# A prologue rebuilt around batch 0 in a two-layer transformer kernel, with context's normalisation moved behind the first projection

**Trace summary.** One profiled execution on the slowest core, in us unless ns is written; L12 is line 12 of the kernel. 1 busy time (PEld: TensorE's weight loads), 2 busy tenths in 40 slices (PEclk: granted clock), 3 DMA queues, 4 the chain that ended last, 5 costly groups with the idle time before them and its releaser, 6 DMA issues.

```text
span 835.7 us, 16259 instructions
## 1 busy us (share of the span) xinstructions
PE 806.6 (97%) x6505; PEld 573.1 (69%) x6505; DVE 602.5 (72%) x1167; ACT 447.6 (54%) x759; POOL 209.7 (25%) x249
## 2 busy tenths in 40 slices
PE   2999999999999999899999999999999999999998
PEld 2765677678776666576787656677787655666787
DVE  4596797865857889966824788974766798899610
ACT  1517845863326566557264667667332576567631
POOL 5111313432212312222220212332421231233210
PEclk9999998999999999999999999999999999999999
DMA  9720003000000000001010000000000000000000
GB/s 302 271 103 2 2 5 110 6 26 26 1 26 26 2 1 2 8 2 34 15 37 1 14 2 5 5 10 2 1 0 1 1 2 2 1 2 2 1 26 25
DMA packets 17233, 23.11 MB, mean 28 GB/s; under 512 B 4115, under 2 KB 13312, under 8 KB 17160
## 3 DMA queue, kind: packets, MB, share of 16 engines
q1 hardware_dynamic: 15976, 21.99, 7.9%
q10 hardware_dynamic: 1184, 0.10, 0.1%
HBM read 19.95 MB, written 2.13 MB: 26 GB/s over the span
## 4 chain that ended last, share of the span: by engine, by line
PE 83%; DVE 10%; ACT 2%; issue 2%; POOL 1%; DMA 1%; SPq 0%; ACTq 0%; DVEq 0%; POOLq 0%
PE psum L1018 22%; PE psum L1171 13%; PE psum L1120 11%; PE psum L1150 9%; PE psum L1087 8%; PE psum L1160 6%; PE psum L1027 3%; PE psum L1010 3%; PE psum L1095 3%; PE psum L1106 2%; DVE xhat L759 2%; PE psum L1051 1%; PE psum L1059 1%; ACT probs L689 1%; DVE hT L860 1%
## 5 line engine op out<-in xcount | busy, mean ns | idle before, releaser
L689 ACT ACTIVATE probs<-psum 128x1024 f32<-128x1024 f32 (+1 forms) x192 | 187.7, 1021 | 91.7 <-PE psum L1120 90.5
L856 DVE TENSOR_REDUCE nmax<-psum 128x4 f32<-128x1024 f32 (+1 forms) x192 | 200.3, 1076 | 34.6 <-PE psum L1087 22.7
L1018 PE MATMUL psum<-xT,w_up 128*128 128x256 f32 x512 | 117.8, 382 | 0.3
L1171 PE MATMUL psum<-w_down,hT 128*128 128x256 f32 x512 | 113.6, 380 | 0.0
L1018 PEld LDWEIGHTS psum<-xT,w_up 128*128 128x128 f32 x512 | 95.1, 190 | 21.8 <-issue 5.7
L1171 PEld LDWEIGHTS psum<-w_down,hT 128*128 128x128 f32 x512 | 96.4, 190 | 15.3 <-issue 2.6
L1087 PE MATMUL psum<-hT,q 32*128 32x512 f32 x512 | 100.4, 633 | 1.0 <-DVE nmax L856 0.4
L706 ACT ACTIVATE hT<-psum,b_up 128x256 f32<-128x256 f32 x128 | 53.3, 471 | 75.5 <-PE psum L1018 75.3
L592 POOL TENSOR_TENSOR xhat<-xhat,q 128x512 f32<-128x512 f32 x32 | 41.1, 1285 | 182.6 <-ACT xhat L676 182.6
L632 ACT ACTIVATE xT<-psum,mod_all 128x256 f32<-128x256 f32 x80 | 40.4, 564 | 81.6 <-PE psum L1010 81.3
L592 POOL TENSOR_TENSOR xT<-xT,q 128x512 f32<-128x512 f32 x32 | 42.0, 1314 | 111.1 <-ACT xT L676 111.1
(11 more groups left out here) (113 smaller groups left out, 1192.7 us busy)
## 6 DMA issues: line engine op xcount, KB each, us to landing
gates<-gates_dram SPq DMA_DIRECT2D x8, 512.0 KB, 3.7
x<-in_x SPq DMA_DIRECT2D x8, 256.0 KB, 5.3
w_up<-in_w_up SPq DMA_DIRECT2D x2, 1024.0 KB, 7.5
w_down<-in_w_down SPq DMA_DIRECT2D x2, 1024.0 KB, 10.4
out<-x SPq DMA_DIRECT2D x8, 256.0 KB, 2.2
w_qkv<-in_w_qkv SPq DMA_DIRECT2D x2, 768.0 KB, 9.1
w_kvc<-in_w_kvc SPq DMA_DIRECT2D x2, 512.0 KB, 8.5
probs<-in_w_mod SPq DMA_DIRECT2D x1, 1024.0 KB
```

The costliest lines, as they stand in the source:

```text
L689: reads(a.activation(probs[0:rows, buf, at:at + 2, :], two(full(act, key))[0:rows], ACT.Exp, scale=SCALE), key)
L856: reads(d.tensor_reduce(to, src, AX.X, ALU.max, negate=True), key)
L1018: last = t_.matmul(ps[:, m * N:(m + 1) * N], w[:, kk, at + m * P:at + (m + 1) * P], xT[s][:, kk, :], start=(kk == 0), stop=(kk == KT - 1))
L1171: last = t_.matmul(ps[:, t * D:(t + 1) * D], hT[s][:, f, t * P:(t + 1) * P], w_down[l][:, f, :], start=(f == 0), stop=(f == FT - 1))
```

**Timings so far.**

| what | value |
|---|---|
| time, median of 3 runs | 837.35 us (837.1 to 838.17) |
| the profiled execution: its time, its span | 837.47 us, 835.7 us |
| PE (TensorE) busy | 806.6 us, 97% |
| DVE (VectorE) busy | 602.5 us, 72% |
| ACT (ScalarE) busy | 447.6 us, 54% |
| POOL (GpSimd) busy | 209.7 us, 25% |
| PE's share of the chain that ended last | 83% |

**Reference program.**

```python
# block 0, per batch; 16 heads of 16 channels
c_proj = silu(c) @ W_mod + b_mod
shift_a, scale_a, gate_a, shift_m, scale_m, gate_m = split(c_proj, 6)
qkv = (_ln(x) * (1 + scale_a) + shift_a) @ W_qkv + b_qkv
x = x + gate_a * (attention(q, k, v) @ W_proj + b_proj)
q_c = _ln(x) @ W_qc + b_qc
k_c, v_c = split(_ln(context) @ W_kvc + b_kvc, 2)
x = x + attention(q_c, k_c, v_c) @ W_cproj + b_cproj
h = gelu((_ln(x) * (1 + scale_m) + shift_m) @ W_mlp1 + b_mlp1)
x = x + gate_m * (h @ W_mlp2 + b_mlp2)
# block 1: the same shape, with rotary q and k, modulated norms at all three sites,
# and k, v of the cross attention from the context as it is (no norm)
```

**Modification.** The order begins with batch 0 and batch 1, whose rows are the first loads of the queue, with `w_qkv` right behind them; `MERGE` and `PLACES` are new throughout. The context stage is split: its statistics (`cstats`) stand behind the first self attention, and its normalisation and transpose (`context`) behind that block's output projection; its rows now share a buffer with `hT`. Products whose results are not read (`keep_going`) run on TensorE, eight ahead of the modulation products and three behind the first transposes. VectorE does silu and the first statistics ahead of the masks, the bias transpose stands behind the modulation products, and column biases are loaded in two groups and awaited where they are first used.

```diff
+IDLE_PRODUCTS = (8, 3)
...
-        return out + ([("bias", b, l, 0)] if (l, 0) in PRE else []) + [("proj", b, l, c), ("add", b, l, 0)]
+        out += ([("cstats", b)] if l == 0 else []) + ([("bias", b, l, 0)] if (l, 0) in PRE else []) + [("proj", b, l, c)]
+        return out + ([("context", b)] if l == 0 else []) + [("add", b, l, 0)]
...
-        if l == 0:
-            out += [("context", b)]
         out += self_in(l)
...
 MERGE = (
-    (1, 2), (2, 2), (1, 1), (3, 2), (0, 2), (3, 1), (2, 1), (0, 1), (2, 1), (0, 1), (1, 1), (3, 1), (0, 2), (1, 2), (3, 2), (2, 1),
...
+    (0, 2), (1, 2), (0, 2), (1, 2), (2, 2), (0, 1), (3, 3), (1, 1), (2, 1), (1, 1), (0, 1), (3, 1), (1, 3), (0, 1), (1, 2), (3, 1),
...
-        ctx_in = [q[s][0:S, 0, :] for s in per]
-        ctx_hat = [q[s][0:S, 1, :] for s in per]
+        ctx_in = [hT[s][0:S, 4, :] for s in per]
+        ctx_hat = [hT[s][0:S, 5, :] for s in per]
...
             load(0)
             sp.dma_start(w_mod[:, :, 0:2 * D], cols(ins["w_mod0"])[:, :, 0:2 * D]).then_inc(first_mods, 16)
-            sp.dma_start(ctx_in[0], ins["ctx"][0]).then_inc(ctx_loaded[0], 16)
+            load(1)
+            load_weights("w_qkv0")
+            load(2)
+            load(3)
+            for b in range(SLOTS):
+                sp.dma_start(ctx_in[b], ins["ctx"][b]).then_inc(ctx_loaded[b], 16)
             load_weights("w_kvc0")
-            load_weights("w_qkv0")
-            for b in range(1, SLOTS):
-                sp.dma_start(ctx_in[b], ins["ctx"][b]).then_inc(ctx_loaded[b], 16)
-                load(b)
...
+            for st in ahead[:-1]:
+                stage(st)
             dve.wait_ge(ident_load, 16)
...
             last.then_inc(masks_ready, 1)
...
+            stage(ahead[-1])
             dve.wait_ge(bias_turned, 1)
...
-            for st in ahead:
-                stage(st)
...
-            pe.wait_ge(ident_load, 16)
-            pe.wait_ge(mod_rows_load, 16 * len(mod_rows_of))
-            t_.transpose(psum[:, 6, 0:2 * MODS], mod_rows, ident[0:2 * MODS, 0:2 * MODS]).then_inc(bias_turned, 1)
+            def keep_going(bank, times):
+
+                ones = v[0][:, 0].rearrange("p a b -> p (a b)")
+                for _ in range(times):
+                    t_.matmul(psum[:, bank, 0:N], ones[:, 0:P], ones[:, 0:N], start=True, stop=True)
+
+            pe.wait_ge(v_ones, 1)
+            keep_going(7, IDLE_PRODUCTS[0])
             pe.wait_ge(pro_dve, 3)
             pe.wait_ge(first_mods, 16)
...
             last.then_inc(mods_full, 1)
+            pe.wait_ge(ident_load, 16)
+            pe.wait_ge(mod_rows_load, 16 * len(mod_rows_of))
+            t_.transpose(psum[:, 6, 0:2 * MODS], mod_rows, ident[0:2 * MODS, 0:2 * MODS]).then_inc(bias_turned, 1)
...
                     ln(*st[1:])
+                    if st == first_ln:
+                        pe.wait_ge(bias_read, 1)
+                        keep_going(6, IDLE_PRODUCTS[1])
```

More of the change, by code:

```diff
@@ L159 @@
 PLACES = (
-    "012013012304142046142046201260124062072406420642602346026426043046306404640260463043604602642063406760425206740260401046"
-    "120364126026410621064062145402614206740241624501264501406210230120102320123423240324602643602643246240323406704261624126"
-    "406742624062304204620645204605206202601206402562046724602620601426045234062502062564605230461230136401304616430463640130"
-    "423064524026051062450101420461026432323462012364201462402463236423246016401624506240264162462156204624067246024024201234"
-    "620640146214624462036426020120643246012406723641062456023643260423064234623642304610246701706101012320623010126456245450"
-    "260124604212601264360346340230462406042624062467042164264624062403643603642063016402346024104216421612406232406342346026"
-    "43067306230467236402634063523462301064102101232323010101010"
+    "010120120620430623043064230462067046207247042604206246702742074024024602704620454024202403642064504062704236420124010421"
+    "012346124067421604264012304612364236024350623640120241067042102301210232301012320241260124620762467426407046236024624062"
+    "640264014206240642642616414260472042064204624072460104216462410246034301460245026141204206426054235062403267012416742161"
+    "624154025401246320101260621064232346234023012463046306436030641460142046206204526420640267402304624023643604604260264032"
+    "014620420146126421024603403643063201264301246042650150624056024602450142604501014602063201320202320102642054502450104261"
+    "045260162064106214506402640624026452065462060264026402062056240624072470421462312602036401624062502650562401670426012630"
+    "46207670245024502641206420706027645420540120101010123232323"
 )
@@ L365, in build @@
         halved, normed, max_lifted = slots("halved"), slots("normed"), slots("max_lifted")
-        cond_load, ident_load, mod_rows_load, cols_load, rows_load, first_mods, rest_mods, w_ln_load = (
-            sem("cond_load"), sem("ident_load"), sem("mod_rows_load"), sem("cols_load"), sem("rows_load"), sem("first_mods"), sem("rest_mods"), sem("w_ln_load"))
+        cond_load, ident_load, mod_rows_load, cols_load, rest_cols_load, rows_load, first_mods, rest_mods, w_ln_load = (
+            sem("cond_load"), sem("ident_load"), sem("mod_rows_load"), sem("cols_load"), sem("rest_cols_load"), sem("rows_load"), sem("first_mods"), sem("rest_mods"), sem("w_ln_load"))
         w_load = {name: sem("load_" + name) for name in ("w_qkv0", "w_kvc0", "w_layer0", "w_layer1", "w_mlp1")}
@@ L424, in build @@
         ]
-        by_cols = [
-            (b_qk[:], ins["b_qk_cols"]), (b_qc[:], ins["b_qc_cols"]), (b_kc[:], ins["b_kc_cols"]),
-            (b_up[0][:], ins["b_up0_cols"]), (b_up[1][:], ins["b_up1_cols"]),
-        ]
+        first_cols = [(b_qk[:], ins["b_qk_cols"]), (b_kc[:], ins["b_kc_cols"])]
+        rest_cols = [(b_qc[:], ins["b_qc_cols"]), (b_up[0][:], ins["b_up0_cols"]), (b_up[1][:], ins["b_up1_cols"])]
         by_rows = [
@@ L473, in build @@
         ahead, rest = ORDER[:first_stage], ORDER[first_stage:]
+        first_ln, first_k, first_up = (ORDER[names.index(n)] for n in ("ln", "k", "up"))
+        first_qc = [st for st in ORDER if st[0] == "q" and st[3] == CROSS][0]
         first_s = [st[0] for st in ORDER].index("s")
@@ L488, in load_context @@
                 if b >= SLOTS:
-                    brought(sp, ("p", b - SLOTS, 1, CROSS, 1, 1))
+                    brought(sp, ("down", b - SLOTS, 1))
                 sp.dma_start(ctx_in[s], ins["ctx"][b]).then_inc(ctx_loaded[s], 16)
@@ L547, in _ @@
                         load_gates(b + SLOTS)
-                    elif st == ("p", b, 1, CROSS, 1, 1):
+                    elif st == ("down", b, 1):
                         load_context(b + SLOTS)
@@ L597, in stage @@
                     ln_std(*st[1:])
-                elif st[0] == "context":
+                elif st[0] == "cstats":
                     context(b)
@@ L712, in _ @@
                 a.dma_start(dst, src).then_inc(mod_rows_load, 16)
+            for dst, src in first_cols:
+                a.dma_start(dst, src).then_inc(cols_load, 16)
             act.wait_ge(cond_load, 16)
             a.activation(silu[:, 1], silu[:, 0], ACT.Exp, scale=-1.0).then_inc(pro_exp, 1)
-            for dst, src in by_cols:
-                a.dma_start(dst, src).then_inc(cols_load, 16)
-            act.wait_ge(cols_load, 16 * len(by_cols))
-            act.wait_ge(masks_ready, 2)
+            for dst, src in rest_cols:
+                a.dma_start(dst, src).then_inc(rest_cols_load, 16)
             for st in ORDER:
                 b = st[1]
+                if st == first_k:
+                    act.wait_ge(masks_ready, 2)
+                elif st == first_up:
+                    act.wait_ge(rest_cols_load, 16 * len(rest_cols))
                 if st[0] == "ln":
@@ L760, in ln_xhat, with context_stats @@
                 last.then_inc(xhat_ready[s], 1)
+            def context_stats(b):
+                s = b % SLOTS
+                dve.wait_ge(ctx_loaded[s], nth(b, 1) * 16)
+                dve_wrote.wait(dve, dve_wrote.wrote(d.bn_stats(c_stats[s][:], ctx_in[s])))
+                d.bn_aggr(c_mv[s][:], c_stats[s][:]).then_inc(c_mv_ready[s], 1)
             def context(b):
                 s, e = b % SLOTS, nth(b, 1)
-                dve.wait_ge(ctx_loaded[s], e * 16)
-                dve_wrote.wait(dve, dve_wrote.wrote(d.bn_stats(c_stats[s][:], ctx_in[s])))
-                d.bn_aggr(c_mv[s][:], c_stats[s][:]).then_inc(c_mv_ready[s], 1)
                 dve.wait_ge(c_mv_ready[s], e)
@@ L930, in stage @@
                     ln_xhat(*st[1:])
+                elif st[0] == "cstats":
+                    context_stats(b)
                 elif st[0] == "context":
@@ L959, in _ @@
             last.then_inc(consts_ready, 1)
+            dve.wait_ge(pro_exp, 1)
+            d.tensor_scalar(silu[:, 2], silu[:, 1], 1.0, None, ALU.add).then_inc(pro_dve, 1)
+            dve.wait_ge(pro_dve, 1)
+            d.reciprocal(silu[:, 1], silu[:, 2]).then_inc(pro_dve, 1)
```

(28 more changed lines are left out.)

**Forecast.** TensorE was taken to bound the kernel, with time to be had at the front: 8.8 us earlier, less moved transposes (half of 3.68 us at most), left about 7 us, a little given back: 830.5 us, from 827.5 to 835.

**Effect.** The kernel needs nearly the same time, 0.42% less.

The kernel after takes 834.12 us (median of 8 runs, 832.47 to 835.35), the kernel before 837.81 us (8 runs, 837.1 to 839.65): a ratio of 0.9958 with the 95% interval [0.9949, 0.9967]. The time lies inside the forecast range, but the gain of 3.7 us is only about half of the 6.9 us that were forecast.

A forecast was written before the change was run, and what follows sets the result against it.

The forecast's parts named there:

- The front: Stretch before the first projection: this was to start near 13.5 us instead of 22.30, 8.8 us earlier.
- The transposes that move behind the start: Two batches' transposes, moved behind the first projection, were to cost half of 3.68 us at most.
- The idle products: Products on TensorE in the prologue whose results are not read: said to fall in waits, with no gain counted.
- moving context's passes out of the front: Context's passes leave the stretch before the first projection; no cost was named for their new place.
- VectorE's pace: Early on only two batches feed TensorE and VectorE must keep pace: a little of about 7 us given back.
- The risk named: New order of stages and PSUM banks: if 10 us of mid-kernel TensorE idle doubled, about 840 us; slower 0.06.

**Why the prediction was right in its direction and its front, and wrong in the size of the gain.**

The forecast was 830.5 us, 6.9 us under the 837.35 us that were known; measured were 3.7 us (834.12 against 837.81).

**The front: right, and a little too careful.** The forecast put the first projection near 13.5 us instead of 22.30, from the durations of its chain: silu, two pairs of statistics, masks, normalisation, modulation, copy. It started at 12.51 us, 9.8 us earlier than before. Of the 1.0 us beyond the forecast the idle products brought 0.7: without them it started at 13.23 us. Statistics and masks went a little quicker than the rounded sum (the first normalisation began at 9.25 us, not at 10).

**The transposes that move behind the start: right.** For the transposes of the two batches that now follow the first projection, the forecast was half of 3.68 us at most. They take 0.60 and 0.63 us.

**The idle products: put at nothing, and most of the measured gain is theirs.** The forecast said only that these products, whose results are not read, fall in waits. Without them the kernel took 836.95 us, 2.8 us more, and its ratio to the kernel before was 0.9993 [0.9982, 1.0004], no gain that is clear of noise. So the direction came out right in part by luck: this term, put at nothing, brought 2.8 us, and another one put at nothing, the collision below, cost 2.7 to 4.5 us. Without the idle products the modulation products took 3.56 us instead of 1.85 and the first projections 8.70 instead of 7.14. TensorE with nothing to do ahead of these products ran them at half its pace, the 1.2 of its two levels of 1.2 and 2.4 GHz, and the filler brought the full pace forward. This is read from the durations: sixteen such products took the same 3.56 us near 115 us, where the granted clock is recorded as 0.50. The record of the granted clock reads 1.00 in the front with and without the filler. The Trainium skill has the rule in "TensorE: Matmul & The Clock Gate", Part 1: the default state is throttled, and activity releases it; the trace agrees, with the 3.56 and 1.85 us.

**The step that failed: moving context's passes out of the front was taken as free.** The forecast let them vanish from the stretch and expected only "a little" to be given back, by VectorE's pace; its sum left a gain of about 7 us and its number took 6.9, so next to nothing stood for this. In their new place TensorE waits 4.5 us for them, in four places, against 0.2 us before. The main cause of the missing gain is a collision: the context's normalisation on VectorE becomes ready in the moment in which GpSimd starts to add the bias to x, and VectorE's instruction does not finish until GpSimd is through. It takes up to 2.47 us instead of 0.41. With that one addition on GpSimd moved ahead of the context's statistics, and the order of TensorE, VectorE and ScalarE unchanged, the kernel took 829.59 us, 4.5 us less. (That this is 0.9 us from the forecast is partly luck again, since it holds the 2.8 us of the idle products that the forecast had not counted.) In its profile TensorE's idle time is 2.7 us shorter, and the clock's fall near 115 us costs 1.7 us instead of 5.1; in the three other runs the mean clock was 0.995, so that less of the gain is the clock's there. At nearly the same clock the gain is 2.7 to 3.0 us: the kernel after took 832.47 us in its one run at 0.996, these three runs 829.44 to 829.78.

The Trainium skill has a collision of this kind in "SBUF — State Buffer", section "Who interferes with whom": VectorE in a mode that uses two ports contends with GpSimd, `tensor_scalar` can enter such a mode, and "Whoever issues first gets the shared pair for the whole instruction; the other fully blocks". The trace agrees: the normalisation ended at 82.74 us, 0.14 us after GpSimd's second addition had ended at 82.60, and it took 0.40 us where GpSimd was idle. That the shared ports are the reason is the page's account; the runs show the collision and its end, but not the mode in which VectorE ran.

**The risk named was the right kind, and about half as large.** The forecast said that TensorE's 10 us of idle time behind the front might double and eat the gain. It rose from 10.2 to 14.5 us.

**What stays open: the clock near 120 us.** From the kernel before to the kernel after, the sum of the traces is -9.8 us at the start of the projections, +4.1 us of TensorE's idle time behind it (before: 813.4 us from 22.30 to the end less 799.1 busy, 14.3; after: 819.8 less 801.4, 18.4) and +2.3 us of busy time, together -3.4 us, the difference of the spans. Of the 2.3 us, 1.2 are the transposes of the two batches that moved behind the start. The granted clock near 120 us cost 1.7 us more after than before (5.1 against 3.4). In both kernels it fell during the 48 narrow products of 8 columns that make the modulation of block 1. Six products of 256 columns put among them did not hold it, and leaving the narrow ones out gave TensorE idle waits in the same place, behind which it fell too. That the clock takes these microseconds is in the records: of 23 runs of the kernel before, 20 had a mean clock of 0.995 or 0.996; of the eight of the kernel after, seven had 0.992 or 0.994, and the one at 0.996 took 832.47 us, 5.2 us under the median of those 23 (837.63). Why its fall lasts longer is not shown. In the traces it began 2.9 us after the first narrow product in the kernel after, 5.2 us after it in the kernel before and 5.3 us after it with GpSimd's addition moved, and it lasted 10.2, 6.8 and 3.4 us.

**What to carry to other kernels.**

When a pass of one engine moves to another place, read what the other engines do in that place, and not only whether the engine itself has room: here 0.41 us of VectorE work became up to 2.47 us and held up TensorE, which was busy 98% of the span. Look for one instruction whose median and maximum have parted in the trace after; that can be a collision, and changing the order of the other engine alone can undo it. Where TensorE waits for its first operands, products that nobody reads can be worth more than the time they fill.

**What the runs showed of the hardware that was not expected.**

- A VectorE `tensor_scalar` from and to the on-chip buffer, on 77x256 float32, took 0.40 us alone, 1.27 us beside one GpSimd addition of 128x512, and 2.11 and 2.47 us beside two in a row. In the kernel after it ended 0.14 us after GpSimd's last each time.
- A standstill of TensorE can be followed by a lower clock. After a wait of 2.14 us the granted clock went from 1.00 to 0.50 for 6.8 us in one trace; after the same wait in another trace it stayed at 1.00.
- The time of one kernel follows its granted clock: the kernel after took 832.47 us at a mean clock of 0.996, 833.9 to 834.18 us at 0.994, and 835.01 to 835.35 us at 0.992.
- The record of the granted clock can miss a slow start: it reads 1.00 in the first 12 us of the kernel without idle products, while sixteen products of 8 columns took 3.56 us there, as long as at a recorded 0.50 near 115 us of the kernel after.
